# One shared attention chain for batches 2 and 3, four additions moved to VectorE, the last 12 tiles accumulated in PSUM and copied by ScalarE

## The chip, the cores and the metric

The kernel runs on one core of a Trainium2 chip. The metric is the device time of the execution in microseconds. The chip's engines run side by side, each through its own list of instructions in the written order: TensorE (matmuls, PE in the profile), VectorE (DVE), ScalarE (ACT), GpSimd (POOL) and SyncE (SP), which here only issues transfers. They wait for each other by semaphores.

## The reference

For each of 4 batches `x` is 1024 rows by 1024 columns, float32. The rows fall into 8 blocks of 128.

```
r[b,n]   = sum over the 128 rows of block n of x[b]            (8 x 1024 per batch)
keys     = r @ Wk.T, divided by its root mean square, times rms_weight
attn     = softmax over the 8 blocks of keys . cond[1]
P[b]     = (attn @ r) @ Wo.T                                    (one row of 1024 per batch)
y        = x + P[b]
out      = x + (y - mean(y)) / sqrt(var(y) + 1e-6) * gamma + beta
```

With the row's mean and inverse deviation `s`, out = x * A + C, where A = 1 + s * gamma and C = s * gamma * P - s * mean * gamma + beta. A and C are of low rank: for one tile both come out of a matmul with few terms.

## The kernel before

A tile is 128 rows by 1024 columns, one block; there are 32, tile t being block t % 8 of batch t / 8. All of `x` is brought into SBUF (`X`), with the two weight matrices first staged in the places of batches 2 and 3 and transposed into `WkT` and `WoT`. The results overwrite `X` and are stored two tiles at a time.

**The chain of a batch** makes P. `sums` (TensorE, four parts a batch, into `psB`), `r_copy` (ScalarE), `sums_t` (transposes), `rt_copy` (VectorE), `keys` and `values` (TensorE, four parts of 16 matmuls each: the values are r @ Wo.T, weighted afterwards), `kk_sum` (ScalarE), `score` (VectorE), `rows` (TensorE), then a string of operations on one partition: `row_a`, `key_rms` (ScalarE), `row_b`, `softmax_exp` (ScalarE), `row_c`; `attn_col` (TensorE) and `col_a` (VectorE) spread the weights, `p_rows` (TensorE) makes P on 128 partitions and in columns, and `p_copy` (ScalarE) puts it into `Pb`, which holds two batches. From P's columns `col_b` (VectorE), `c_rows` (TensorE) and `rc_copy` (VectorE) make the rows of C.

**The statistics.** For each tile GpSimd's `add_p` writes x + P into one of two places of `x2` and waits, from tile 2 on, until ScalarE's `square` has read the place it writes. `square` subtracts the mean (`neg_mu`, from `rowsum` of each tile and the sum of P) and sums the squares. After each four tiles `first_rstd` (ScalarE) takes a first inverse root by logarithm and exponential, and `stats(g)` on GpSimd, ten small dependent operations, refines it and splits it into bfloat16 parts `SM`. `stats` of group g stands behind `add_p` of tile 4g+4, the first one behind tile 3 and the last at the end.

**The output.** `stat_rows` (TensorE) transposes `SM`, `lt_copy` (VectorE) puts it into `LT`, and then each tile takes a pair of matmuls into `psA` (`a_tile`), a multiply on VectorE, a pair into `psC` (`c_tile`) and an addition on VectorE. In the loops over t on TensorE and VectorE the `a` side of tile t comes before the `c` side of tile t-1. `a_tile` waits until the multiply before has read `psA`, `c_tile` until the addition before has read `psC`. `stat_rows` for the next four tiles stands behind the last `a_tile` of a group and stops TensorE until the statistics are there.

**What sets the order.** Every engine's list is written out by hand. On TensorE and VectorE the steps of the chains are put at places: place 2t is between the `a` side and the `c` side of step t, place 2t+1 is behind it. `START` is the place at which a batch's chain begins, `TE` and `VE` are the steps' distances from it. So attention for batch 2 (`attn_col` and `col_a` at 15 and 14, `p_rows` at 16) is at tiles 7 and 8, and for batch 3 at tiles 15 and 16. On ScalarE the steps are put behind the square of a tile (`R_AT`, `KK_AT`, `RMS_AT`, `EXP_AT`, `P_AT`), and one row sum follows each square, but for the tiles in `NO_SUM` (none) and `TWO_SUMS`. An engine that reaches a step too early stands still there with all that is written behind it.

Lines in the profile: L279 is `add_p`, L290 to L313 `stats`, L337 `rowsum`, L371 `p_copy`, L385 `square`, L506 `rt_copy`, L530 to L542 `row_b`, L551 the last operation of `row_c`, L588 `lt_copy`, L592 the multiply, L597 the addition; on TensorE L673 `sums`, L692 `keys` and `values`, L727 P's rows, L761 both pairs of a tile.

## Time and profile before

| | |
|---|---|
| runs | 177.11, 177.21, 176.95 us; median 177.11 |
| profiled execution | 177.01 us |
| its span | 175.3 us |
| mean granted TensorE clock | 0.802 |
| busy: TensorE, VectorE | 145.1 us (83%), 114.7 us (65%) |
| busy: ScalarE, GpSimd | 101.1 us (58%), 95.6 us (55%) |
| chain that ended last | GpSimd 30%, TensorE 26%, DMA 11%, ScalarE 10%, issue 10%, VectorE 6% |

The span runs from the first to the last instruction. The page's slices show transfers at their full rate up to about 61 us. The tile loop fills what lies behind.

### The profile page before, as it was taken

The page shows a single profiled execution, that of the slowest core. Times are in us where ns is not written, and L with a number is a line of the kernel's source. Part 1 is how long each engine was busy: PE and PEld are TensorE (multiplying, and loading weights), DVE is VectorE, ACT ScalarE, POOL GpSimd, SP SyncE. Part 2 cuts the span into 40 slices and gives each one's busy share as a digit, 9 for nine tenths or more (in the row PEclk, how much of TensorE's full clock was granted, in tenths as well). Part 3 has the DMA queues.
Part 4 walks back from the last instruction along what each step waited for, and adds up shares of the span by engine and source line. Part 5 has one row for each costly group of instructions (what it writes and reads, how often), then busy time and mean ns, then how long its engine had stood idle before and what let it go on. Part 6 is the DMA issues. An engine that isn't in the chain of part 4 may idle for free.

```text
span 175.3 us, 3353 instructions
## 1 busy us (share of the span) xinstructions
PE 145.1 (83%) x1249; PEld 63.1 (36%) x1249; DVE 114.7 (65%) x191; ACT 101.1 (58%) x209; POOL 95.6 (55%) x134
## 2 busy tenths in 40 slices
PE   3896998998989796999999799973979588878860
PEld 1233897986335422442323442421413001111100
DVE  0340745473220466677959899989489899998972
ACT  2094864445789369999695987968081562510000
POOL 7200000000496798899896589989079989740000
PEclk9999999999699997599999789996555555555555
DMA  3999999999999970060614235516032554345556
GB/s 151 407 417 413 409 407 409 408 410 405 406 409 405 408 306 2 4 241 0 239 78 165 103 140 239 201 44 239 0 147 112 222 210 199 152 196 203 239 225 253
DMA packets 10831, 42.17 MB, mean 241 GB/s; under 512 B 552, under 2 KB 576, under 8 KB 10816
## 3 DMA queue, kind: packets, MB, share of 16 engines
q1 hardware_dynamic: 10816, 41.96, 60.0%
q8 instruction: 10, 0.16, 0.4%
q14 instruction: 5, 0.04, 0.1%
HBM read 25.18 MB, written 16.78 MB: 239 GB/s over the span
## 4 chain that ended last, share of the span: by engine, by line
POOL 30%; PE 26%; DMA 11%; ACT 10%; issue 10%; DVE 6%; SPq 4%; POOLq 0%; DVEq 0%; ACTq 0%
POOL x L279 23%; DMA X<-in_L_cond_Wo_dram 11%; PE psB L692 8%; PE psC L761 5%; DVE X L597 5%; PE psB L673 4%; ACT x L385 4%; SPq L224 3%; ACT rowjunk L337 2%; PE psA L782 2%; PE psC L782 2%; ACT Pb L371 1%; PE psA L761 1%; PE ps L749 1%; PE psA L727 1%
## 5 line engine op out<-in xcount | busy, mean ns | idle before, releaser
L279 POOL TENSOR_TENSOR x<-X,Pb 128x1024 f32<-128x1024 f32 x32 | 74.9, 2368 | 49.3 <-ACT Pb L371 49.3
L385 ACT ACTIVATE x<-x,negmu 128x1024 f32<-128x1024 f32 x32 | 36.6, 1144 | 16.3 <-POOL x L279 16.0
L597 DVE TENSOR_TENSOR X<-X,psC 128x1024 f32<-128x1024 f32 x32 | 39.0, 1218 | 8.8 <-PE psC L761 7.9
L592 DVE TENSOR_TENSOR X<-X,psA 128x1024 f32<-128x1024 f32 x32 | 38.9, 1215 | 2.6 <-PE psA L761 2.5
L337 ACT ACTIVATE rowjunk<-X 128x1024 bf16<-128x1024 f32 x32 | 33.6, 1050 | 7.5 <-DMA X<-in_x_dram 7.2
L761 PE MATMUL psC<-ROWS,LT 96*128 96x512 bf16 x64 | 27.8, 529 | 9.9 <-DVE X L597 9.9
L761 PE MATMUL psA<-ROWS,LT 96*128 96x512 bf16 x64 | 26.9, 515 | 2.4 <-DVE LT L588 0.8
L673 PE MATMUL psB<-X,ones 128*32 128x512 f32 x128 | 17.0, 646 | 1.6 <-DMA X<-in_x_dram 1.6
L692 PE MATMUL psB<-WkT,rT 128*32 128x256 f32 (+1 forms) x320 | 17.2, 352 | 0.0
L692 PE MATMUL psB<-WoT,rT 128*32 128x256 f32 (+1 forms) x320 | 16.3, 339 | 0.0
L761 PEld LDWEIGHTS psC<-ROWS,LT 96*128 96x128 bf16 x64 | 4.7, 109 | 28.3 <-issue 27.9
L761 PEld LDWEIGHTS psA<-ROWS,LT 96*128 96x128 bf16 x64 | 4.8, 107 | 21.5 <-issue 16.1
L692 PEld LDWEIGHTS psB<-WkT,rT 128*32 128x32 f32 x320 | 9.4, 112 | 5.5 <-issue 2.6
L692 PEld LDWEIGHTS psB<-WoT,rT 128*32 128x32 f32 x320 | 9.5, 109 | 4.7 <-issue 2.7
L782 PE MATMUL psA<-identF,X 128*128 128x128 f32 x64 | 8.6, 277 | 1.2 <-DMA X<-in_L_cond_Wo_dram 0.7
L793 PE MATMUL psC<-ROWS 96*128 96x512 bf16 x22 | 7.0, 483 | 2.9 <-POOL ROWS L248 2.9
L506 DVE COPY rT<-psB 128x128 f32<-128x128 f32 x8 | 1.9, 285 | 10.5 <-PE psB L683 10.5
L605 DVE COPY WoT<-psC 128x512 f32<-128x512 f32 x8 | 5.2, 686 | 4.8 <-PE psC L782 4.8
L782 PE MATMUL psC<-identF,X 128*128 128x128 f32 x64 | 8.3, 273 | 0.0
L605 DVE COPY WkT<-psC 128x512 f32<-128x512 f32 x8 | 5.2, 685 | 4.2 <-PE psC L782 4.1
L782 PEld LDWEIGHTS psA<-identF,X 128*128 128x128 f32 x64 | 6.9, 140 | 2.2 <-DMA X<-in_L_cond_Wo_dram 1.0
L782 PEld LDWEIGHTS psC<-identF,X 128*128 128x128 f32 x64 | 7.2, 140 | 0.0
(115 smaller groups left out, 143.3 us busy)
## 6 DMA issues: line engine op xcount, KB each, us to landing
X<-in_x_dram SPq DMA_DIRECT2D x8, 2048.0 KB, 23.5
out_dram<-X SPq DMA_DIRECT2D x15, 1024.0 KB, 4.0
X<-in_L_cond_Wk_dram SPq DMA_DIRECT2D x4, 1024.0 KB, 16.2
X<-in_L_cond_Wo_dram SPq DMA_DIRECT2D x4, 1024.0 KB, 20.2
out_dram<-X SPq DMA_DIRECT2D x2, 512.0 KB, 2.8
x<-in_L_cond_ln_gamma_dram SPq DMA_DIRECT2D x1, 4.0 KB
x<-in_L_cond_ln_beta_dram SPq DMA_DIRECT2D x1, 4.0 KB
x<-in_cond_dram SPq DMA_DIRECT2D x1, 4.0 KB
```

The source lines that it names most:

```text
L224: sp.dma_start(stage(at)[:, k0:k0 + 3:2, :], dram[:, k0:k0 + 3:2, :]).then_inc(landed[m], 16)
L279: pool.tensor_tensor(x2[:, t % 2, :], X[:, t * H:(t + 1) * H], Pb[:, (t // NT % 2) * H:(t // NT % 2 + 1) * H], ALU.add).then_inc(x2_done, 1)
L337: act.activation(rowjunk[:, :], x_tile(b, j), ACT.Copy, scale=-1.0 / H, accum_out=negx[:, bass.ds(b * NT + j, 1)]).then_inc(rowsum_done, 1)
L385: act.activation(x2[:, j % 2, :], x2[:, j % 2, :], ACT.Square, bias=negmu[:, bass.ds(b * NT + j, 1)], accum_out=sqs[:, bass.ds(b * NT + j, ...
L592: dve.tensor_tensor(x_tile(b, j), x_tile(b, j), psA[:, :], ALU.mult).then_inc(mult_done, 1)
L597: dve.tensor_tensor(x_tile(b, j), x_tile(b, j), psC[:, :], ALU.add).then_inc(final_done, 1)
L605: dve.tensor_copy(WT[:, 4 * h:4 * h + 4, k * P:(k + 1) * P], psC[:, h * HALF:(h + 1) * HALF].rearrange("p (c k) -> p c k", c=4)).then_inc( ...
L673: last = mm(psB[32 * q:32 * q + 32, 0:HALF], ones[:, 3 - i:35 - i], X[:, at:at + HALF], start=(i == 0), stop=(i == NT // 2 - 1))
L692: last = mm(psB[32 * q:32 * q + 32, at + lo:at + lo + n], rT[:, c, :], WT[:, c, k:k + n], start=(c == 0), stop=(c == HC - 1))
L761: last = mm(ps[:, f * HALF:(f + 1) * HALF], LT[:, j // G, (j % G) * P:(j % G + 1) * P], ROWS[0:K3, at + f * HALF:at + (f + 1) * HALF], sta ...
L782: last = nc.tensor.transpose(ps[:, c * P:(c + 1) * P], X[:, at:at + P], identF[:, :])
L793: mm(psC[:, 0:HALF], ROWS[0:K3, 0:P], ROWS[0:K3, 0:HALF], start=True, stop=True)
```

## The change

- `CHAINS` has three chains: batch 0, batch 1, and batches 2 and 3 in one. The shared chain collects eight parts of sums into one `psB`, takes `sums_t`, `rt_copy`, `keys`, `values`, `score`, `rows`, `row_a`, `row_b` once for both batches, and has two attention columns, two `p_rows`, two `col_b`, two `c_rows` and two `rc_copy`. Its `attn_col` and `col_a` are at place 23, `p_rows` at 24 and 29.
- Batch 1's P goes in two halves through one half of `psB` (`p_rows_half`, `p_copy_half`), so that batch 2's sums can start in the other. Its `row_b`, `row_c` and `col_a` stand at places 0, 1 and 2, behind the first multiplies; before, all of them but the last stood ahead of multiply 0.
- The last operation of `row_c` is a `tensor_tensor` with its factor in PSUM instead of a `tensor_scalar`.
- x + P for tiles 0 to 3 is made by VectorE (`head_add`) into the places of the last four tiles of `X`; the load of these tiles waits for the four squares. GpSimd's additions begin with tile 4.
- `stats` stays on GpSimd for groups 0 (behind tile 5) and 1 (behind tile 7). Groups 2 to 7 are on VectorE, group g behind step 4g-2, with the intermediate values in PSUM.
- Tiles 20 to 31 (`LATE`) are built in one of three places `psB`, `psA`, `psC`: `late_a` writes A, VectorE multiplies by x into the same place (`mult_late`), `late_c` adds C onto it by accumulating, and ScalarE copies the place out to `X` (`evac`), four tiles behind its squares. From the fourth late tile on, `late_a` waits for the copy three tiles back.
- On ScalarE tiles 0 to 3 have no row sum behind them and tiles 4 and 5 two.

```diff
-        START = {1: -10, 2: 4, 3: 20}
-        TE = dict(sums_t=-1, keys=1, values=6, rows=8, sums=8, attn=11, p_rows=12, c_rows=17)
-        VE = dict(rt_copy=-1, score=6, row_a=7, row_b=8, row_c=9, col_a=10, col_b=15, rc_copy=18)
-        R_AT = {1: 0, 2: 4, 3: 13}
-        KK_AT = {1: 3, 2: 10, 3: 18}
-        RMS_AT = {1: 3, 2: 11, 3: 20}
-        EXP_AT = {1: 3, 2: 13, 3: 20}
-        P_AT = {1: 6, 2: 14, 3: 22}
-        NO_SUM, TWO_SUMS = (0, 4), (8, 8)
+        CHAINS = ((0,), (1,), (2, 3))
+        ROW_BASE = (0, 16, 32)
+        AROW_DONE = (9, 9, 11)
+        COL_A_DONE = (11, 11, 15)
+        PP_DONE = 17
+        COL_B_DONE = (16, 32, 53, 58)
+        PE_AT = {1: dict(values=(-2, -1, -1, 0), attn=2, p_rows=(3, 5), c_rows=(9,)),
+                 2: dict(sums=(0, 4, 6, 7, 8, 9, 10, 11), sums_t=13, keys=(15, 16, 17, 18), values=(19, 20, 21, 22),
+                         rows=20, attn=23, p_rows=(24, 29), c_rows=(26, 34))}
+        DVE_AT = {1: dict(row_b=0, row_c=1, col_a=2, col_b=(6,), rc_copy=(10,)),
+                  2: dict(rt_copy=14, score=19, row_a=20, row_b=21, row_c=22, col_a=23, col_b=(25, 31),
+                          rc_copy=(28, 38))}
+        ACT_AT = {1: dict(r_copy=1, kk=3, rms=4, exp=5, v=5, p=(6,)),
+                  2: dict(r_copy=10, kk=13, rms=13, exp=14, v=15, p=(15, 17))}
+        NO_SUM, TWO_SUMS = (0, 1, 2, 3), (4, 5)
...
+            sp.wait_ge(sq_done, HEAD)
             load_x(3, 1)
-            with sp.Fori(0, B * NT // 2 - 1) as i:
+            with sp.Fori(0, LATE // 2) as i:
                 sp.wait_ge(final_done, 2 * i + 2)
                 sp.dma_start(out_dram[:, bass.ds(2 * i, 2), :],
                              X[:, bass.ds(2 * i * H, 2 * H)].rearrange("p (n h) -> p n h", h=H)).then_inc(stored, 16)
+            for t in range(LATE, B * NT - 2, 2):
+                sp.wait_ge(evac_done, t + 2 - LATE)
+                sp.dma_start(out_dram[:, t:t + 2, :],
+                             X[:, t * H:(t + 2) * H].rearrange("p (n h) -> p n h", h=H)).then_inc(stored, 16)
             for t in range(B * NT - 2, B * NT):
-                sp.wait_ge(final_done, t + 1)
+                sp.wait_ge(evac_done, t + 1 - LATE)
                 sp.dma_start(out_dram[:, t, :], X[:, t * H:(t + 1) * H]).then_inc(stored, 16)
...
-            for t in range(B * NT):
+            pool.wait_ge(p_ready, 1)
+            for t in range(HEAD, B * NT):
                 if t % NT == 0:
                     pool.wait_ge(p_ready, t // NT + 1)
                 add_p(t)
-                if t == G - 1:
+                if t == HEAD + 1:
                     stats(0)
-                if t > G and t % G == 0:
-                    stats(t // G - 1)
-            stats(B * NT // G - 1)
+                if t == NT - 1:
+                    stats(1)
...
+            def kk_sum(c):
+                act.wait_ge(k_done, c + 1)
+                if c == 2:
+                    act.wait_ge(x2_done, NT - HEAD)
+                act.activation(Pb[:, bass.ds((c % 2) * H, QK)], psB[:, 0:QK], ACT.Square,
                                accum_out=st[:, 1:2]).then_inc(kk_summed, 1)
-            def key_rms(b):
-                act.wait_ge(row_step, ROW_STEPS * b + 1)
-                act.activation(sc[1], sc[0], ACT.Ln).then_inc(row_act, 1)
-                act.wait_ge(row_act, 4 * b + 1)
-                act.activation(sc[2], sc[1], ACT.Exp, scale=-0.5).then_inc(row_act, 1)
-            def softmax_exp(b):
-                act.wait_ge(row_step, ROW_STEPS * b + 7)
-                act.activation(sc[6], sc[5], ACT.Exp, accum_out=sc[7][:, 0:1]).then_inc(row_act, 2)
...
+            def p_copy_half(b, h):
+                act.wait_ge(pb_psum, 2 * b + h + 1)
+                if h:
+                    act.wait_ge(pt_psum, b + 1)
+                act.activation(Pb[:, bass.ds((b % 2) * H + h * HALF, HALF)], psB[:, HALF:H], ACT.Copy,
+                               accum_out=sumP[:, 4 * b + h:4 * b + h + 1]).then_inc(p_ready if h else p_half_copied, 1)
...
+            def evac(t):
+                act.wait_ge(c_ready, t + 1)
+                act.activation(x_tile(*divmod(t, NT)), late_slots[(t - LATE) % 3][:, :], ACT.Copy).then_inc(evac_done, 1)
...
+                    if t == at["p"][0]:
+                        if c == 1:
+                            p_copy_half(1, 0)
+                            p_copy_half(1, 1)
+                        else:
+                            p_copy(2)
+                    if c == 2 and t == at["p"][1]:
+                        p_copy(3)
                 for _ in range(0 if t in NO_SUM else 2 if t in TWO_SUMS else 1):
                     if summed < B * NT:
                         rowsum(*divmod(summed, NT))
                         summed += 1
+                if t - 4 >= LATE:
+                    evac(t - 4)
+            for t in range(B * NT - 4, B * NT):
+                evac(t)
...
+            def row_c(c):
+                done, after = row_ops(c)
+                n = len(CHAINS[c])
+                dve.wait_ge(row_act, 4 * c + 4)
+                step = 8
+                if n == 2:
+                    done(dve.reduce_sum(sc[7][:, 0:n], sc[6].rearrange("o (g k) -> o g k", g=n), AX.X))
+                    after(step)
+                    step += 1
+                done(dve.reciprocal(inv[:, 0:n], sc[7][:, 0:n]))
+                after(step)
+                for g in range(n):
+                    dst = arow[g].rearrange("o (q u i) -> o q u i", q=4, u=2)[:, :, :, 4 * g:4 * g + 4]
+                    src = by_batch(sc[6], n)[:, g, :, :].unsqueeze(1).broadcast_to([1, 4, 2, 4])
+                    by = inv[:, g:g + 1].unsqueeze(2).unsqueeze(3).broadcast_to([1, 4, 2, 4])
+                    done(dve.tensor_tensor(dst, src, by, ALU.mult))
+            def col_a(c):
+                done, _ = row_ops(c)
+                dve.wait_ge(acol_psum, c + 1)
+                for g in range(len(CHAINS[c])):
+                    done(dve.tensor_copy(attn[g][:, 0:P], psum_attn[g]))
+                    done(dve.tensor_tensor(acol[:, 4 * g:4 * g + 4], qmask[:, :], psum_attn[g][:, 0:4], ALU.mult))
...
+            def head_add(j):
+                dve.wait_ge(p_ready, 1)
+                dve.wait_ge(w_psum, 4 * HC)
+                dve.tensor_tensor(head_tile(j), x_tile(0, j), psA[:, :], ALU.add).then_inc(y0_done, 1)
             def mult(b, j):
                 dve.wait_ge(a_ready, b * NT + j + 1)
                 dve.tensor_tensor(x_tile(b, j), x_tile(b, j), psA[:, :], ALU.mult).then_inc(mult_done, 1)
+            def mult_late(t):
+                slot = late_slots[(t - LATE) % 3]
+                dve.wait_ge(a_ready, t + 1)
+                dve.tensor_tensor(slot[:, :], x_tile(*divmod(t, NT)), slot[:, :], ALU.mult).then_inc(mult_done, 1)
+            def stats(g):
+                at = slice(g * G, (g + 1) * G)
+                done = lambda ins: ins.then_inc(stat_step, 1)
+                after = lambda n: dve.wait_ge(stat_step, STAT_STEPS * g + n)
+                dve.wait_ge(r0_step, 2 * (g + 1))
+                after(0)
+                dve.wait_ge(lt_psum, g)
+                done(dve.tensor_scalar(dv, sqs[:, at], 1.0 / H, EPS, ALU.mult, ALU.add))
+                after(1)
+                done(dve.tensor_tensor(dn1, dv, r0[:, at], ALU.mult))
+                after(2)
+                done(dve.tensor_tensor(dn2, dn1, r0[:, at], ALU.mult))
+                after(3)
+                done(dve.tensor_scalar(dn1, dn2, -0.5, 1.5, ALU.mult, ALU.add))
+                after(4)
+                done(dve.tensor_tensor(dRM[:, :, 0], dn1, r0[:, at], ALU.mult))
+                after(5)
+                done(dve.tensor_tensor(dRM[:, :, 1], dRM[:, :, 0], negmu[:, at], ALU.mult))
+                after(6)
+                part = lambda i: SM[:, :, 0:18].rearrange("p t (v i j) -> p t v i j", i=3, j=3)[:, :, :, i, :]
+                rep = lambda ap: ap.unsqueeze(3).broadcast_to([P, G, 2, 3])
+                done(dve.tensor_copy(part(0), rep(dRM)))
+                after(7)
+                done(dve.tensor_tensor(dRMd, dRM, part(0)[:, :, :, 0], ALU.subtract))
+                after(8)
+                done(dve.tensor_copy(part(1), rep(dRMd)))
+                after(9)
+                done(dve.tensor_tensor(part(2), rep(dRMd), part(1), ALU.subtract))
...
+            for j in range(HEAD):
+                head_add(j)
             rt_copy(1)
             rc_copy(0)
             score(1)
...
+            row_a(1)
             lt_copy(0, 0)
             for t in range(B * NT):
                 b, j = divmod(t, NT)
-                mult(b, j)
+                if t < LATE:
+                    mult(b, j)
+                else:
+                    mult_late(t)
                 if t % G == G - 1 and t + 1 < B * NT:
                     lt_copy(*divmod((t + 1) // G, NG))
                 chain_steps(2 * t)
-                if t:
+                if 0 < t <= LATE:
                     add(*divmod(t - 1, NT))
                 chain_steps(2 * t + 1)
-            add(B - 1, NT - 1)
+                if t % G == G - 2 and POOL_STATS <= (t + 2) // G < B * NT // G:
+                    stats((t + 2) // G)
...
+            def p_rows_half(b, h):
+                pe.wait_ge(row_step, ROW_BASE[b] + COL_A_DONE[b])
+                pe.wait_ge(v_copied, b + 1)
+                if h:
+                    pe.wait_ge(p_half_copied, 1)
+                p_row(b, 2 * h, HALF, p_halves)
+                pe.wait_ge(p_halves, 2 * b + h + 1)
+                p_row(b, 2 * h + 1, HALF + QK, pb_psum)
+                if h:
+                    p_cols(b)
...
+            def late_a(t):
+                k = t - LATE
+                slot = late_slots[k % 3]
+                pe.wait_ge(lt_ready, t // G + 1)
+                if k == 0:
+                    pe.wait_ge(p_ready, B)
+                elif k == 1:
+                    pe.wait_ge(mult_done, LATE)
+                elif k == 2:
+                    pe.wait_ge(final_done, LATE)
+                else:
+                    pe.wait_ge(evac_done, k - 2)
+                j = t % NT
+                for f in range(2):
+                    last = mm(slot[:, f * HALF:(f + 1) * HALF], LT[:, j // G, (j % G) * P:(j % G + 1) * P],
+                              ROWS[0:K3, f * HALF:(f + 1) * HALF], start=True, stop=False,
+                              skip_group_check=True)
+                last.then_inc(a_ready, 1)
+            def late_c(t):
+                slot = late_slots[(t - LATE) % 3]
+                pe.wait_ge(mult_done, t + 1)
+                j = t % NT
+                for f in range(2):
+                    last = mm(slot[:, f * HALF:(f + 1) * HALF], LT[:, j // G, (j % G) * P:(j % G + 1) * P],
+                              ROWS[0:K3, H + f * HALF:H + (f + 1) * HALF], start=False, stop=True,
+                              skip_group_check=True)
+                last.then_inc(c_ready, 1)
...
             for t in range(B * NT):
                 b, j = divmod(t, NT)
-                a_tile(b, j)
-                if t % G == G - 1 and t + 1 < B * NT:
+                if t < LATE:
+                    a_tile(b, j)
+                else:
+                    late_a(t)
+                if t % G == G - 1 and t < LATE:
                     stat_rows(*divmod((t + 1) // G, NG))
                 chain_steps(2 * t)
-                if t:
+                if 0 < t <= LATE:
                     c_tile(*divmod(t - 1, NT))
+                elif t > LATE:
+                    late_c(t - 1)
+                if t % G == G - 1 and LATE < t < B * NT - 1:
+                    stat_rows(*divmod((t + 1) // G, NG))
                 chain_steps(2 * t + 1)
-            c_tile(B - 1, NT - 1)
+            late_c(B * NT - 1)
```

## Rows read from the trace of the kernel before

**Rows 1.** Windows: stretch, busy of PE, PEld, DVE, ACT, POOL; clock; DMA share; GB/s

```profile
63.00:121.00 58.00, 51.01 (x463) 19.84 (x456) 46.88 (x76) 48.95 (x105) 50.27 (x59) 0.90 0.34 135
121.00:158.00 37.00, 30.12 (x96) 7.46 (x96) 31.90 (x37) 15.11 (x30) 26.60 (x39) 0.50 0.39 157
158.00:175.30 17.30, 9.79 (x20) 1.35 (x18) 12.21 (x11) 0.00 (x0) 0.00 (x0) 0.50 0.57 228
...
70.00:80.00 10.00, 9.54 (x84) 4.15 (x88) 6.61 (x14) 9.59 (x20) 8.75 (x13) 0.75 0.27 107
```

**Rows 2.** Chain that ended last: shares by line; then start, length, what

```profile
POOL x L279 23%; DMA X<-in_L_cond_Wo_dram 11%; PE psB L692 8%; PE psC L761 5%; DVE X L597 5%; PE psB L673 4%; ACT x L385 4%; SPq L224 3%; ACT rowjunk L337 2%; PE psA L782 2%; PE psC L782 2%; ACT Pb L371 1%; PE psA L761 1%; PE ps L749 1%; PE psA L727 1%
...
169.92 1.02 PE psC L761 x2
170.97 1.22 DVE X L597
```

**Rows 3.** Groups of the page: operation, count | busy, mean ns | idle

```profile
L279 POOL TENSOR_TENSOR x<-X,Pb 128x1024 f32<-128x1024 f32 x32 | 74.9, 2368 | 49.3 <-ACT Pb L371 49.3
L385 ACT ACTIVATE x<-x,negmu 128x1024 f32<-128x1024 f32 x32 | 36.6, 1144 | 16.3 <-POOL x L279 16.0
L597 DVE TENSOR_TENSOR X<-X,psC 128x1024 f32<-128x1024 f32 x32 | 39.0, 1218 | 8.8 <-PE psC L761 7.9
L592 DVE TENSOR_TENSOR X<-X,psA 128x1024 f32<-128x1024 f32 x32 | 38.9, 1215 | 2.6 <-PE psA L761 2.5
L337 ACT ACTIVATE rowjunk<-X 128x1024 bf16<-128x1024 f32 x32 | 33.6, 1050 | 7.5 <-DMA X<-in_x_dram 7.2
```

**Rows 4.** Timeline, TensorE: start, us, engine, line, tiles, count, [idle before]

```profile
79.22 0.60 PE L761 MATMUL psA<-ROWS,LT 96*128 96x512 bf16 x2
79.75 1.07 PE L692 MATMUL psB<-WkT,rT 128*32 128x256 f32 x16
...
94.91 1.47 PE L727 MATMUL psB<-Pb,attn 32*128 32x256 f32 x8
...
123.18 2.54 PE L727 MATMUL psB<-Pb,attn 32*128 32x256 f32 x8
...
126.52 1.01 PE L761 MATMUL psC<-ROWS,LT 96*128 96x512 bf16 x2
...
127.33 1.06 PE L761 MATMUL psA<-ROWS,LT 96*128 96x512 bf16 x2
```

**Rows 5.** Timeline of the first tiles, 46 to 80 us

```profile
46.15 9.37 POOL L279 TENSOR_TENSOR x<-X,Pb 128x1024 f32<-128x1024 f32 x4 [40.15 <-ACT Pb L371]
...
51.26 0.49 DVE L506 COPY rT<-psB 128x128 f32<-128x128 f32 x2 [5.26 <-PE psB L683]
...
64.16 1.22 DVE L592 TENSOR_TENSOR X<-X,psA 128x1024 f32<-128x1024 f32 x1 [1.13 <-PE psA L761]
...
68.99 1.00 ACT L371 ACTIVATE Pb<-psB 128x1024 f32<-128x1024 f32 x1
...
75.44 0.23 POOL L313 TENSOR_TENSOR SM<-RMd,SM 128x24 bf16<-128x24 f32 x1
...
79.86 1.22 DVE L592 TENSOR_TENSOR X<-X,psA 128x1024 f32<-128x1024 f32 x1 [0.73 <-PE psA L761]
```

**Rows 6.** Timeline, small VectorE operations of the chains

```profile
59.28 0.19 DVE L530 SCALAR_TENSOR_TENSOR ps<-ps,ROWS 1x8 f32<-1x8 f32 x1 [0.47 <-ACT ROWS L362]
...
61.26 1.32 DVE L551 TENSOR_SCALAR ROWS<-ROWS 1x32 f32<-1x32 f32 x1
...
88.63 0.25 DVE L542 TENSOR_SCALAR ROWS<-ps 1x8 f32<-1x8 f32 x1
...
118.24 2.33 DVE L551 TENSOR_SCALAR ROWS<-ROWS 1x32 f32<-1x32 f32 x1
```

**Rows 7.** Timeline, GpSimd's additions that waited for P of batches 2 and 3

```profile
98.20 2.38 POOL L279 TENSOR_TENSOR x<-X,Pb 128x1024 f32<-128x1024 f32 x1 [3.36 <-ACT Pb L371]
...
127.95 2.36 POOL L279 TENSOR_TENSOR x<-X,Pb 128x1024 f32<-128x1024 f32 x1 [5.10 <-ACT Pb L371]
```

352 lines of the change are left out of this document (204 added, 148 removed).

## The prediction

> **What bounds the kernel now.** I read the page's busy shares and 40 slices first, then the windows, the chain of waits and the timeline. The windows show two regimes [rows 1]. From 63 to 121 us VectorE, ScalarE and GpSimd are each busy about 47 to 50 of 58 us; from 121 us VectorE is busy 31.9 of 37 us, and from 158 us it and TensorE are alone. In the chain GpSimd's additions hold the largest share, 23%, and at its end stands a ring of VectorE addition, 1.2 us, and `psC` matmuls, 1.0 us [rows 2]. The groups give the loads: 32 additions of 2.37 us on GpSimd, 64 tile operations of 1.22 on VectorE, 32 squares and 32 row sums on ScalarE [rows 3]. So there are two near-equal bounds: GpSimd leads with additions and statistics and is done by 158 us, VectorE needs two operations per tile throughout. To gain, the change has to shorten both and keep each fed.
>
> Span 175.3 us against the profiled execution's own 177.01: 1.7 us lie around the span, and I sum in span time. The runs' median is 177.11, 0.1 above.
>
> **The change, part by part.** I follow each engine's written order, starting each instruction when its engine and its releaser are free. Start to start, a VectorE tile operation is 1.15 us, a row sum 1.05, a square 1.15 (1.25 before its sum is read), a GpSimd addition 2.35 [rows 3]. At full clock a matmul pair of a tile, or the four last-place matmuls of an attention row, keep TensorE 0.55 and 0.5 us, one part of keys, values or sums 1.0 [rows 4].
>
> *Head and first tiles.* Four additions on VectorE replace four on GpSimd: 4 x 1.15 from 46.1 us, under the 5.3 us that VectorE waits before `rt_copy(1)` at 51.3 [rows 5], so they cost nothing there. Squares 0 to 3 then follow at ScalarE's pace and end near 53, `stats(0)` near 56.3, and tile 0's multiply, behind `rows(1)` and one part of values on TensorE, starts at 59.7 against 64.2 [rows 5]. That is 4.5 us of lead, and I give it back at once: `row_b(1)` now stands behind multiply 0, `row_c(1)` (63.1) before multiply 1, and the two halves of P pass one after another through half of `psB` (65.9; copy 66.2; second half and columns 69.2). P of batch 1 is ready at 69.9, where it was at 70.1 [rows 5]. ScalarE then has a row sum, square 7 and the first root, so `stats(1)` again starts near 72.8 and ends at 75.6 on GpSimd. TensorE waits there for it, and tile 4's multiply starts at 79.4 (before 79.9 [rows 5]). GpSimd has finished one tile fewer than before.
>
> *Tiles 4 to 10.* VectorE takes `stats` for groups 2 to 7: ten dependent operations of 0.19 to 0.25 us like those of `row_b` [rows 6], 0.22 from start to start, 2.25 us, 13.5 in all. The walk gives multiplies 5, 6, 7, 8, 9, 10 at 83.1, 86.6, 91.7, 95.5, 98.6 and 101.9: 7 multiplies, 7 additions (16.1), one group of statistics, two small copies, `rt_copy`, `score`, `row_a`, `row_b` (6.1 together) and about 4.4 of waits for TensorE, which now also carries all eight sums parts. `row_b(2)` ends at 106.0.
>
> *The wait inside tile 10.* `stats(3)` follows `row_b(2)` on VectorE. ScalarE, stopped at its place 13 for keys and row sums of the shared chain, can only then do exponential 0.2, row sum 1.05, square 15 1.25, two roots 0.6, some 0.1 of waking: 3.25 us of idle VectorE, with TensorE held behind at `stat_rows`. Bounds: 0 if ScalarE were ahead, 5.1 as the longest stop of GpSimd for this chain now [rows 7]. I take the sum, 3.25. Multiply 11 starts at 111.5.
>
> *The shared chain.* It saves one `rt_copy`, `score`, `row_a`, `row_b` on VectorE (some 2.6 us), eight parts of keys and values (8 us) on TensorE, and the stretching of the last `row_c` operation, which took 1.32 and 2.33 us beside GpSimd's additions where `L542`, with its input in PSUM, took 0.25 [rows 6]. I take 0.25 for each new small operation, as all have an operand in PSUM; the other end, a wait for GpSimd's addition each time, is 2.35. Behind that row: the Trainium skill's "SBUF — State Buffer" (section "SBUF: two separate sides") describes one port pair that VectorE, in a mode that uses two ports or with two SBUF inputs, and GpSimd lock for a whole instruction. By this rule, with which the two long rows agree, the new operations escape, and the sum is the same as by `L542`; a lock on each of the ten in one group would make that group up to 23.5 instead of 2.25 us.
> What the sharing costs is time: attention for batch 2 sits at place 24 (tile 12), where it sat at tile 8. Multiply 11, copy, `values`, `row_c(2)`, addition 10, two attention columns, `col_a(2)` lead to 116.0; P rows 1.4, P columns 0.6, copy 1.1 [rows 4, 5]: P of batch 2 at 119.3. GpSimd has ended addition 15 at about 96.5 and stands idle 23 us, where it stood 3.4 before batch 2 and 5.1 before batch 3 [rows 7].
>
> *Tiles 12 to 19.* After that GpSimd runs its last 16 tiles with no statistics: 37.6 us, plus about 1 where squares 18 and 19 are late behind P's copy of batch 3. `stats(4)`, at the end of tile 14, needs square 19: ready at 132.4 while VectorE arrives at 126.6, 5.9 us idle (0 if P of batch 2 comes 6 us sooner, 8 if 2 us later). From 132.4: statistics 2 x 2.25, two `lt_copy` 0.9, `col_b(3)` 1.15, `rc_copy` 0.7, multiplies 15 to 19 and additions 14 to 18, 10 x 1.15: 18.75 in all, so multiply 20 starts at 151.15.
>
> *Last 12 tiles.* Here 12 additions leave VectorE (12 x 1.15 = 13.8, nearly what its statistics add) for ScalarE, which has the 1.0 us copies as in `L371` [rows 5] beside squares of 1.15, 2.15 against GpSimd's 2.35 per tile, so they hide until tile 31. Two ends for a late tile: 1.2 us (VectorE, or a ring of three places: 0.6 + 1.2 + 0.6 + 1.0 + waking 0.4 = 3.8 over 3), or 1.75 at half clock, as two pairs then take 1.7 us [rows 4]. I take 1.2. Multiply 20, addition 19, multiplies 21 and 22, `stats(6)`, multiply 23, `lt_copy`, a wait for the `a` pair, multiplies 24 to 26, `stats(7)`: 151.15 + 4 x 1.15 + 2.25 + 1.15 + 0.45 + 0.7 + 3 x 1.2 + 2.25 = 166.15. Square 31 and its root are ready at 160, so they don't bind. Then multiply 27 1.15, copy 0.45, `a` pair 0.7, four multiplies 5.0 (173.45), the last `c` 0.7, its copy 1.05, and the tail of 3.1 us that follows the last tile now (172.2 to 175.3): 178.3.
>
> The sum: 178.3 + 1.7 = **180.0 us**, 3 more than the profiled 177.01. Seen as a balance from tile 4: before, VectorE needs 92.3 us to its end (79.9 to 172.2); after, about 77.5 of work, 16 of waits that are named above or for TensorE, and 2.2 more for `c` and copy behind the last multiply.
>
> **Rivals.**
> A, the gain arrives. For it: VectorE's work from tile 4 falls (12 additions and a chain's steps against 13.5 us of statistics) and GpSimd is relieved of six statistics groups (16.5 us) and four additions. If the waits at tiles 10 and 14 (3.25 + 5.9) do not come about, because TensorE's parts overlap better and ScalarE reaches place 13 just in time, 178.3 - 9.15 + 1.7 = 170.9. Against: the exponential to square 15 is serial on one engine whatever its arrival.
>
> B, the clock, slower still. In the stretch from 121 us the granted clock is 0.50 to the end, with TensorE busy 30.1 of 37 us, and 0.75 from 70 to 80 [rows 1]. The change adds long idle times of TensorE by my walk: 70 to 75.6, 105 to 111.5, 128 to 134. At half clock the work behind each costs its 1.0 us parts and 0.55 pairs nearly twice: 1.8 at tile 3 and 4, 2.4 at values and P rows (1.47 against 2.54 us for P [rows 4]), and 0.5 for each of 7 late tiles, so up to 7.7: 187.7 if all, 184 if half. It decides once two of these hold. The Trainium skill's "TensorE: Matmul & The Clock Gate" (part 1) says that a gate halves the array's clock when the engine has been less busy; the rows at 0.50 agree, and by it the time would be B's, 184, not 180.
>
> C, no change: relief and waits cancel, 176.7 to 177.4. It needs just one of the waits, 3.1 us, to go.
>
> **Chances.** The forecast (177.5 to 182.5) 0.40, B (above) 0.24, A 0.28, C 0.08. A difference under 0.2% is about what this measurement can't tell from none. Range: 172.0 leaves out the lower third of A, 186.0 the worst of B. Slower 0.64, same 0.08, faster 0.28.
>
> **What would show it.** Multiply 4 near 79.4; GpSimd idle some 20 us before its 13th addition, released by the copy of P; VectorE idle over 3 us before the statistics of group 3 and over 5 before those of group 4; late multiplies 1.2 to 1.3 us apart. It is wrong if P of batch 2 is ready by 113, or if ScalarE does not stand at `kk_sum(2)`.

## The result, and the profile after

The changed kernel takes 205.82 us (median of 4 runs, 204.98 to 206.65), the kernel before 177.03 in the same job: 1.163 times the time (95% interval 1.157 to 1.169). The forecast was 180.0 us with a range to 186. The sign was right, the size was missed by 25.8 us, and the time lies outside the range. Executions of one kernel can lie up to 2.3% apart; where they do, the figure given for it is the median of those within 1.5% of its fastest.

The profiled execution took 206.65 us, its span is 204.9. In the changed kernel L307 is the addition of x + P, L365 the row sum, L441 the square, L455 the copy of a late tile, L696 and L736 multiply and addition, L701 the multiply of a late tile, L711 to L731 the statistics on VectorE; on TensorE L819 is `sums`, L838 `keys` and `values`, L876 P's rows, L919 `stat_rows`, L931 the pairs of the first 20 tiles, L955 and L965 the pairs of a late tile. In the other kernels the numbers are shifted; there the tiles and shapes tell the operation. The page's groups that answer to [rows 3] (operation, count | busy us, mean ns | idle before, releaser):

```profile
L307 POOL TENSOR_TENSOR x<-X,Pb 128x1024 f32<-128x1024 f32 x28 | 65.3, 2358 | 93.5 <-ACT Pb L406 66.4
L365 ACT ACTIVATE rowjunk<-X 128x1024 bf16<-128x1024 f32 x32 | 33.6, 1050 | 7.8 <-DMA X<-in_x_dram 7.5
L441 ACT ACTIVATE x<-x,negmu 128x1024 f32<-128x1024 f32 x28 | 31.9, 1140 | 4.6 <-POOL x L307 4.5
L736 DVE TENSOR_TENSOR X<-X,psC 128x1024 f32<-128x1024 f32 x20 | 24.4, 1218 | 11.5 <-PE psC L931 11.2
L696 DVE TENSOR_TENSOR X<-X,psA 128x1024 f32<-128x1024 f32 x20 | 24.3, 1216 | 10.4 <-PE psA L931 10.3
L455 ACT ACTIVATE X<-psB 128x1024 f32<-128x1024 f32 x4 | 4.1, 1023 | 17.3 <-PE psB L965 17.3
L711 DVE TENSOR_SCALAR ps<-sqs 128x4 f32<-128x4 f32 x6 | 1.0, 164 | 20.1 <-ACT r L451 20.0
L819 PE MATMUL psB<-X,ones 128*32 128x512 f32 x128 | 20.4, 739 | 1.8 <-DMA X<-in_x_dram 1.8
```

Of these lines only the last is dearer than before; in the kernel before it reads

```profile
L673 PE MATMUL psB<-X,ones 128*32 128x512 f32 x128 | 17.0, 646 | 1.6 <-DMA X<-in_x_dram 1.6
```

The other operations cost what they cost: the addition 2358 ns against 2368, the square 1140 against 1144. For them the loss is all in the right-hand column. Idle time before GpSimd's additions rose from 49.3 to 93.5 us, VectorE now stands 20 us before its statistics (L711), and a copy (L455) that did not exist before waits 17.3 us.

The windows of [rows 1], of the changed kernel (same columns):

```profile
63.00:121.00 58.00, 42.05 (x281) 12.54 (x281) 33.92 (x67) 28.32 (x62) 21.53 (x19) 0.72 0.26 103
121.00:158.00 37.00, 24.74 (x81) 8.34 (x79) 22.91 (x44) 24.14 (x49) 25.50 (x11) 0.50 0.22 86
158.00:204.90 46.90, 23.91 (x79) 7.13 (x79) 24.71 (x48) 20.62 (x30) 11.73 (x6) 0.57 0.45 179
```

No engine is near full: in the first stretch VectorE, ScalarE and GpSimd fell from 47 to 50 us of work to 34, 28 and 22. The granted clock fell from 0.90 to 0.72. The kernel is bound by waits.

The longest waits (engine, line <- who ended it: us in total, times, longest):

```profile
POOL x L307 <- ACT x L441: 27.1, 9, 10.9
DVE ps L711 <- ACT r L451: 20.0, 4, 6.7
ACT X L455 <- PE psB L965: 17.3, 3, 11.1
```

The longest waits of the first and the third, and half of the second's 20.0 us, belong to one circle. The timeline shows it for the last groups of tiles (start, us, engine, line, tiles, [idle before]; what lies between is left out, as in the later timelines):

```profile
163.77 1.22 DVE L701 TENSOR_TENSOR psB<-X,psB 128x1024 f32<-128x1024 f32 x1
165.66 1.06 PE L965 MATMUL psB<-ROWS,LT 96*128 96x512 bf16 x2
166.76 1.02 ACT L455 ACTIVATE X<-psB 128x1024 f32<-128x1024 f32 x1 [11.06 <-PE psB L965]
167.68 1.14 ACT L441 ACTIVATE x<-x,negmu 128x1024 f32<-128x1024 f32 x1
...
168.98 6.95 POOL L307 TENSOR_TENSOR x<-X,Pb 128x1024 f32<-128x1024 f32 x3 [10.86 <-ACT x L441]
...
173.59 0.17 DVE L711 TENSOR_SCALAR ps<-sqs 128x4 f32<-128x4 f32 x1 [4.75 <-ACT r L451]
...
175.57 1.22 DVE L701 TENSOR_TENSOR psB<-X,psB 128x1024 f32<-128x1024 f32 x1
...
179.10 1.02 ACT L455 ACTIVATE X<-psB 128x1024 f32<-128x1024 f32 x1 [5.54 <-PE psB L965]
...
193.47 1.02 ACT L455 ACTIVATE X<-psA 128x1024 f32<-128x1024 f32 x1 [5.54 <-PE psA L965]
```

ScalarE's list has the copy of tile t-4 ahead of the square of tile t+1. At 155.7 it reached the copy of tile 20, which can only be made after tile 20's multiply (163.77) and `c` pair (165.66). Square 25 stood behind it, GpSimd behind square 25 with its two places full (10.86 us), and the statistics of group 6 (tiles 24 to 27; 173.59) behind square 27. Multiply 24 needs them, and in VectorE's list they stand ahead of multiply 23 (175.57) already. So the next tiles were started only when the last ones had been finished. The turn is made once more: the copy of tile 23 waits 5.54 us (179.10), and squares 28 to 31, which `stats(7)` needs, stand behind it. The copy of tile 27 waits 5.54 us as well (193.47), but behind the last square, where it holds up no statistics.

The milestones of forecast and kernel, in span time. The first four columns are the starts of VectorE's instruction, `stats(g)` being its first operation:

| | multiply 4 | stats(4) | multiply 20 | stats(7) | span |
|---|---|---|---|---|---|
| forecast | 79.4 | 132.4 | 151.15 | 163.9 | 178.3 |
| changed kernel | 85.87 | 143.73 | 163.77 | 187.96 | 204.9 |
| late by | 6.5 | 11.3 | 12.6 | 24.1 | 26.6 |

Of the 26.6 us, 12.6 have come up by multiply 20, 11.4 between it and `stats(7)`, 2.5 behind. Up to multiply 20 the delay comes in places where TensorE stopped and then ran at 1.2 GHz: 5.54 us idle before 79.60, then sums parts of 1.94; 6.40 idle before 118.03, then a part of values of 1.94 and P rows of 2.54 where the forecast had 1.0 and 1.4. The granted clock is 0.50 from 79.6 to 85 us and from 118 to 126 us, and was 0.57 from 63 to 76 us already.

```profile
79.60 0.61 PE L919 MATMUL ps<-identB,SM 128*32 128x128 bf16 x8 [5.54 <-POOL SM L341]
80.47 1.94 PE L819 MATMUL psB<-X,ones 128*32 128x512 f32 x8
...
115.90 0.17 DVE L711 TENSOR_SCALAR ps<-sqs 128x4 f32<-128x4 f32 x1 [3.21 <-ACT r L451]
...
118.03 0.61 PE L919 MATMUL ps<-identB,SM 128*32 128x128 bf16 x8 [6.40 <-DVE SM L731]
118.89 1.94 PE L838 MATMUL psB<-WoT,rT 128*32 128x256 f32 x16
...
123.84 2.54 PE L876 MATMUL psB<-vv,attn 32*128 32x256 f32 x8
```

That was a reading, and so was the circle; the runs tested both.

### The profile page after: what moved, and what is told of

Same layout as the page of the kernel before. It is cut to its first block, busy times and chain, and to the rows that moved or that the text cites. A ratio compares the mean times of both kernels' runs of the same rounds, so it can differ in the third digit from the quotient of the medians.

```text
span 204.9 us, 3005 instructions
## 1 busy us (share of the span) xinstructions
PE 145.1 (71%) x1109; PEld 62.0 (30%) x1109; DVE 110.4 (54%) x234; ACT 110.2 (54%) x215; POOL 74.0 (36%) x70
## 4 chain that ended last, share of the span: by engine, by line
PE 48%; ACT 16%; DVE 16%; DMA 10%; issue 4%; SPq 3%; POOL 1%; ACTq 0%; POOLq 0%; DVEq 0%
PE psB L838 10%; DMA X<-in_L_cond_Wo_dram 10%; PE psB L819 7%; PE psC L931 7%; ACT x L441 7%; PE psB L876 4%; ACT X L455 4%; DVE X L736 4%; PE psA L931 3%; ACT rowjunk L365 3%; SPq L247 2%; PE psA L981 2%; PE ps L919 2%; PE psC L981 1%; DVE X L696 1%
## 5 line engine op out<-in xcount | busy, mean ns | idle before, releaser
L307 POOL TENSOR_TENSOR x<-X,Pb 128x1024 f32<-128x1024 f32 x28 | 65.3, 2358 | 93.5 <-ACT Pb L406 66.4
L365 ACT ACTIVATE rowjunk<-X 128x1024 bf16<-128x1024 f32 x32 | 33.6, 1050 | 7.8 <-DMA X<-in_x_dram 7.5
L441 ACT ACTIVATE x<-x,negmu 128x1024 f32<-128x1024 f32 x28 | 31.9, 1140 | 4.6 <-POOL x L307 4.5
L736 DVE TENSOR_TENSOR X<-X,psC 128x1024 f32<-128x1024 f32 x20 | 24.4, 1218 | 11.5 <-PE psC L931 11.2
L919 PE MATMUL ps<-identB,SM 128*32 128x128 bf16 x64 | 4.7, 296 | 36.3 <-DVE SM L731 30.8
L696 DVE TENSOR_TENSOR X<-X,psA 128x1024 f32<-128x1024 f32 x20 | 24.3, 1216 | 10.4 <-PE psA L931 10.3
L819 PE MATMUL psB<-X,ones 128*32 128x512 f32 x128 | 20.4, 739 | 1.8 <-DMA X<-in_x_dram 1.8
L931 PE MATMUL psC<-ROWS,LT 96*128 96x512 bf16 x40 | 17.5, 534 | 3.7 <-DVE X L736 3.7
L931 PE MATMUL psA<-ROWS,LT 96*128 96x512 bf16 x40 | 16.9, 516 | 1.3 <-DVE X L696 1.1
L919 PEld LDWEIGHTS ps<-identB,SM 128*32 128x32 bf16 x64 | 2.6, 124 | 41.4 <-DVE SM L731 35.0
L455 ACT ACTIVATE X<-psB 128x1024 f32<-128x1024 f32 x4 | 4.1, 1023 | 17.3 <-PE psB L965 17.3
L838 PE MATMUL psB<-WoT,rT 128*32 128x128 f32 (+1 forms) x256 | 12.9, 344 | 0.0
L838 PE MATMUL psB<-WkT,rT 128*32 128x128 f32 (+1 forms) x256 | 12.8, 346 | 0.0
L711 DVE TENSOR_SCALAR ps<-sqs 128x4 f32<-128x4 f32 x6 | 1.0, 164 | 20.1 <-ACT r L451 20.0
L838 PEld LDWEIGHTS psB<-WkT,rT 128*32 128x32 f32 x256 | 7.2, 114 | 5.4 <-issue 2.3
L838 PEld LDWEIGHTS psB<-WoT,rT 128*32 128x32 f32 x256 | 7.2, 113 | 4.2 <-issue 2.6
L931 PEld LDWEIGHTS psA<-ROWS,LT 96*128 96x128 bf16 x40 | 3.3, 114 | 13.7 <-issue 12.7
```

Of the source, the lines that this page charges most:

```text
L307: pool.tensor_tensor(x2[:, t % 2, :], X[:, t * H:(t + 1) * H], Pb[:, (t // NT % 2) * H:(t // NT % 2 + 1) * H], ALU.add).then_inc(x2_done, 1)
L365: act.activation(rowjunk[:, :], x_tile(b, j), ACT.Copy, scale=-1.0 / H, accum_out=negx[:, bass.ds(b * NT + j, 1)]).then_inc(rowsum_done, 1)
L441: act.activation(y, y, ACT.Square, bias=negmu[:, bass.ds(b * NT + j, 1)], accum_out=sqs[:, bass.ds(b * NT + j, 1)]).then_inc(sq_done, 1)
L455: act.activation(x_tile(*divmod(t, NT)), late_slots[(t - LATE) % 3][:, :], ACT.Copy).then_inc(evac_done, 1)
L696: dve.tensor_tensor(x_tile(b, j), x_tile(b, j), psA[:, :], ALU.mult).then_inc(mult_done, 1)
L736: dve.tensor_tensor(x_tile(b, j), x_tile(b, j), psC[:, :], ALU.add).then_inc(final_done, 1)
```

## The experiments

Each ratio is against the kernel before, run in the same job.

**Edits of the changed kernel: the circle, the clock, the place of the statistics.**

`copies_eight_back`: ScalarE's copies stand eight tiles back instead of four, so that none of squares 24 to 27 stands behind one.

```diff
-                if t - 4 >= LATE:
-                    evac(t - 4)
-            for t in range(B * NT - 4, B * NT):
+                if t - 8 >= LATE:
+                    evac(t - 8)
+            for t in range(B * NT - 8, B * NT):
                 evac(t)
```

> The changed kernel with ScalarE's copy of a late tile standing eight tiles behind its squares instead of four (copy 20 behind square 28, not behind square 24). Theory (order on ScalarE): in the changed kernel ScalarE stands 11.1 us before copy 20 with square 25 queued behind it, so squares 27 and 31, and with them the statistics of groups 6 and 7, wait for VectorE's own late tiles in a circle; with eight, the statistics of group 6 start when VectorE arrives (168.8 instead of 173.6) and those of group 7 near 181 instead of 188: 198.8 us, 197 to 201. Rival (GpSimd's additions are simply late because P of batch 2 is): the copies' place makes no difference, 205 to 206.5.

Measured 196.85 us, ratio 1.112 (1.107 to 1.117): 9.0 us less. GpSimd goes through five additions without a stop, where it stood 10.86 us:

```profile
155.98 11.61 POOL L307 TENSOR_TENSOR x<-X,Pb 128x1024 f32<-128x1024 f32 x5 [0.51 <-ACT x L441]
```

`stats(6)` and `stats(7)` no longer wait; from multiply 20 (164.01) to `stats(7)` (178.19) pass 14.2 us instead of 24.2, the forecast having 12.75. The circle is shown, and so is its size.

`tensore_kept_busy`: matmuls whose result nobody reads, put where TensorE stops. No value of the kernel changes.

```diff
+            WARM = {3: 14, 7: 10, 11: 34, 15: 26}
+            WARM_LATE = {23: 14, 27: 12}
...
+                if t in WARM:
+                    pe.wait_ge(final_done, t - 1)
+                    warm(WARM[t])
```

> The changed kernel with matmuls whose result nobody reads, put where TensorE stands before the statistics' transposes: 14, 10, 34 and 26 of them behind the a pairs of tiles 3, 7, 11 and 15, 14 and 12 behind the c pairs of tiles 22 and 26. Theory (clock): TensorE's half clock after each of these stops costs 12 to 15 us in all; with the matmuls the parts of sums behind the first stop take 1.0 instead of 1.87 us, P's rows 1.4 instead of 2.5, the late tiles 1.2 instead of 1.7: 195 us, 191 to 199, with a granted clock over 0.85 from 76 to 158 us. Rival (the waits themselves set the time, TensorE has slack in them): 204 to 207 although the clock rises.

Measured 198.42 us, ratio 1.122 (1.117 to 1.126): 7.4 less, with more work on TensorE. The windows of 76 to 121 us, first of the changed kernel, then of this one (the clock is the first number behind the brackets):

```profile
76.00:100.00 24.00, 17.00 (x104) 4.32 (x108) 14.71 (x29) 15.76 (x34) 18.53 (x18) 0.71 0.22 88
100.00:121.00 21.00, 14.60 (x152) 4.93 (x145) 13.40 (x32) 6.24 (x16) 2.16 (x1) 0.83 0.25 101
```

```profile
76.00:100.00 24.00, 21.70 (x163) 6.81 (x165) 16.92 (x31) 15.40 (x32) 20.76 (x18) 0.96 0.23 89
100.00:121.00 21.00, 20.23 (x169) 8.59 (x161) 14.07 (x36) 6.88 (x17) 0.00 (x0) 1.00 0.26 101
```

Multiply 4 comes at 82.91 (85.87), multiply 20 at 156.29 (163.77): 7.5 of the 12.6 us. From 121 to 158 us the clock is only 0.61, and the matmuls behind the `c` pairs of tiles 22 and 26 won nothing: the end comes 7.6 us earlier, as multiply 20 had. The waits before the statistics are what they were (3.21, 6.68, 4.75 and 5.38 us), so the time up to multiply 20 came back with the clock and not by shorter waits there.

`statistics_on_gpsimd`: the changed kernel with all statistics on GpSimd, behind the last addition of their group (`POOL_STATS = 8`, `stats(t // G)` wherever `t % G == G - 1`).

> The changed kernel with the statistics of all groups on GpSimd, each right behind the addition of the group's last tile. Theory (waits): each VectorE group of statistics starts at the end of a wait for ScalarE or close to one, so it is the 2.75 us on GpSimd in place of 2.05 on VectorE at the same point of the chain, and VectorE only idles more: 204 to 208 us. Rival (VectorE's load, 12.3 us of statistics, is what costs): it falls by 8 us or more, to 198 or less.

Measured 204.86 us, ratio 1.159 (1.154 to 1.163). With the shared chain, and at these places, it makes next to no difference which engine does them: GpSimd's wait for P of batch 2, 26.45 us long in the changed kernel, has room for them (9.34 are left of it here). First the changed kernel, then this one:

```profile
128.62 9.30 POOL L307 TENSOR_TENSOR x<-X,Pb 128x1024 f32<-128x1024 f32 x4 [26.45 <-ACT Pb L406]
```

```profile
126.68 9.29 POOL L307 TENSOR_TENSOR x<-X,Pb 128x1024 f32<-128x1024 f32 x4 [9.34 <-ACT Pb L406]
```

The places are one addition earlier than in the kernel before, and GpSimd waits 41.7 us in all for the roots at them. For group 3 it has to be so, since addition 16 needs a P that TensorE makes behind the transposes of `stats(3)`; the later place for the other groups was not tried.

`after_eight_busy`: the first two edits together (without the matmuls behind the `c` pairs of tiles 22 and 26).

> The changed kernel with both repairs: copies eight tiles back, and matmuls nobody reads at TensorE's stops behind the a pairs of tiles 3, 7, 11 and 15 (14, 10, 34, 26). Theory: the two costs stand in different stretches, the clock before tile 20 (7.5 us, tile 20's multiply at 156.3 for 163.8) and the circle behind it (9 us), so they add: 189.5 us, 187.5 to 191.5. Rival (both feed the same late additions on GpSimd): under 12 us together, 194 or more.

Measured 186.7 us (185.73 and 187.74; the other two executions took 188.96 and 189.94), ratio 1.055 (1.047 to 1.063). 19.1 us are back where 9.0 + 7.4 = 16.4 were expected from the parts, so the two causes are different ones and add, or somewhat more than that.

**One part at a time.** What follows takes the parts apart, from both ends.

`separate_chains`: the changed kernel with the kernel before's own chains for batches 2 and 3. Batch 1's places, its P in one piece, the last operation of `row_c` and the order of the row sums are the old ones too; what is called own chains below means all of this.

```diff
-        CHAINS = ((0,), (1,), (2, 3))
+        START = {1: -10, 2: 4, 3: 20}
+        TE = dict(sums_t=-1, keys=1, values=6, rows=8, sums=8, attn=11, p_rows=12, c_rows=17)
+        VE = dict(rt_copy=-1, score=6, row_a=7, row_b=8, row_c=9, col_a=10, col_b=15, rc_copy=18)
```

> The changed kernel without its shared chain: batches 1, 2 and 3 have the chains and places of the kernel before; the four head additions on VectorE, the statistics of groups 2 to 7 on VectorE, the two first groups' places on GpSimd, and the late tiles in three PSUM places with copies four tiles back are those of the change. Theory: the shared chain's late P of batch 2 (128.5 against 98 us) and the TensorE stops it makes are the largest share; tile 20 then comes at about 136 to 140 as before instead of 163.8, and the circle of the late tiles (some 41 us from tile 20 to the end) stays: 179 us, 175 to 185. Rival (statistics on VectorE and the late tiles cost most by themselves): 192 or more.

Measured 197.06 us, ratio 1.115 (1.113 to 1.118). This fell: I expected 179 and that the late P of the shared chain was the largest share; the rival, 192 or more, held. Without the shared chain 20 of the 29 us remain. Multiply 20 came at 154.43, and behind it the circle turned as before. The waits of VectorE before the last two groups of statistics, and of ScalarE for the sums:

```profile
DVE ps L648 <- ACT r L423: 9.8, 2, 5.1
ACT RB L367 <- PE psB L757: 14.0, 4, 10.4
```

The second was not in the forecast; the next run shows where it comes from.

`before_statistics_vectore`: the kernel before, and only the statistics of groups 2 to 7 moved to VectorE (group g behind step 4g-2).

> The kernel before with one part alone: the statistics of groups 2 to 7 on VectorE, at the steps at which the changed kernel has them. Theory (serial waits): VectorE, held at step 4g-2 for the group's square and root, holds the chain steps and TensorE behind it, where GpSimd let it run to the end of the group; six groups cost 1 to 2.5 us each: 183 to 190. Rival (as the statistics' engine made no difference beside the shared chain, it makes none here): 175 to 179.

Measured 191.61 us in one execution and 195.15 to 195.40 in the other three, against 177.23, so there is no interval; the loss is 14 to 18 us, more than the 6 to 13 expected. The timeline, of one of the three, shows why ten operations of 0.17 to 0.19 us cost so much (TensorE, VectorE, ScalarE):

```profile
91.38 0.16 DVE L577 RECIPROCAL ROWS<-ROWS 1x1 f32<-1x1 f32 x1 [1.38 <-ACT ROWS L383]
91.57 2.06 DVE L581 TENSOR_SCALAR ROWS<-ROWS 1x32 f32<-1x32 f32 x1
93.67 0.17 DVE L642 TENSOR_SCALAR ps<-sqs 128x4 f32<-128x4 f32 x1
...
95.81 0.61 PE L827 MATMUL ps<-identB,SM 128*32 128x128 bf16 x8 [5.38 <-DVE SM L662]
...
96.67 1.94 PE L751 MATMUL psB<-X,ones 128*32 128x512 f32 x8
...
100.22 1.94 PE L751 MATMUL psB<-X,ones 128*32 128x512 f32 x8
...
102.22 0.60 ACT L361 ACTIVATE RB<-psB 128x512 f32<-128x512 f32 x1 [10.47 <-PE psB L751]
```

In the kernel before GpSimd began this group (2, tiles 8 to 11) at 85.10 and TensorE transposed it at 90.49. On VectorE it stands behind the chain's `row_c`, which itself waits for ScalarE: it begins at 93.67. TensorE stands 5.38 us, comes back at 1.2 GHz with the sums (granted clock 0.50 from 95.8 to 102 us, 1.00 from 86 to 91), and ScalarE waits 10.47 us for them. Multiply 8 comes at 103.16 where it came at 95.46. The Trainium skill's "TensorE: Matmul & The Clock Gate" (part 1) says that activity is what releases the gate; the 1.94 us parts behind the stop, against about 1.07 before it, agree. The edit moves the engine and the place in the order together; a later place on VectorE was not tried.

`own_chains_stats_gpsimd`: `separate_chains` with the statistics back on GpSimd, the fourth corner of a square.

> The kernel before with the head additions and the late tiles with copies four back; own chains, all statistics on GpSimd. It closes a square with the changed kernel (205.8), statistics on GpSimd beside the shared chain (204.9) and own chains with statistics on VectorE (197.1). Theory (two parts that each stop the same engines at the same tiles): head -2, late circle +6, so 181 us, 179 to 184; then the shared chain alone costs 24 us and the VectorE statistics alone 16, together only 25. Rival (parts add): 196 or more.

Measured 180.63 us, ratio 1.020 (1.016 to 1.023). All four corners have the additions in the head and the late tiles with copies four back:

| | statistics on GpSimd | on VectorE |
|---|---|---|
| own chains | 180.63 | 197.06 |
| shared chain | 204.86 | 205.82 |

Alone, the shared chain costs 24.2 us and VectorE's statistics 16.4; together 25.2. The 24.2 contain the earlier place of the statistics on GpSimd: it waits 41.7 us for the roots there, and 8.5 in the upper left corner, where they stand one addition later. By the traces each opens the same sort of hole (TensorE stopped at `stat_rows`, then slow; P late; GpSimd idle), and the second finds the hole already there. Which of the two is "the" cause can't be said: taking away either alone gives little (9 or 1 us), taking away both gives 25.

`before_late_four` and `before_late_eight`: the kernel before with only the late tiles in three PSUM places, copies four or eight back.

> The kernel before with one part of the change, its last 12 tiles in three PSUM places with ScalarE's copies four tiles behind its squares; chains, statistics and head as before. Theory (order on ScalarE): the circle of copies, squares, statistics and late tiles takes the 41 us from tile 20 to the end that it takes in the changed kernel; from 138.75 this gives 181 to 186 us. Rival (the late part is sound and the rest of the change is the fault): 12 additions fewer on VectorE, 165 to 176.

> The same with the copies eight tiles behind. Theory: the circle is open; GpSimd's last statistics then set the time, ending near 157 as before, and four late tiles and the tail, 15 us, follow: 174 us, 171 to 177. Rival (half clock and the ring of three places cost what the additions save): 177 to 181.

Measured 183.26 us (ratio 1.034, 1.029 to 1.038) and 174.42 (0.986, 0.980 to 0.991). The same part loses 6.0 us or wins 2.8 by one number in ScalarE's order. In the first the circle stops ScalarE again, at the copies of tiles 20 and 23:

```profile
141.88 1.02 ACT L425 ACTIVATE X<-psB 128x1024 f32<-128x1024 f32 x1 [10.09 <-PE psB L877]
...
155.04 1.02 ACT L425 ACTIVATE X<-psB 128x1024 f32<-128x1024 f32 x1 [6.36 <-PE psB L877]
```

In the second the last four multiplies follow each other at the rate that the forecast had assumed (1.14 to 1.37 us apart), and TensorE's clock is up, 0.87 from 158 us on:

```profile
160.63 1.23 DVE L636 TENSOR_TENSOR psC<-X,psC 128x1024 f32<-128x1024 f32 x1 [0.70 <-PE psC L867]
161.77 1.22 DVE L636 TENSOR_TENSOR psB<-X,psB 128x1024 f32<-128x1024 f32 x1
162.99 1.23 DVE L636 TENSOR_TENSOR psA<-X,psA 128x1024 f32<-128x1024 f32 x1
164.36 1.23 DVE L636 TENSOR_TENSOR psC<-X,psC 128x1024 f32<-128x1024 f32 x1
```

That is not so of the earlier ones, and eight back has a price of its own: the place that tile 24 needs comes free only with the copy of tile 21, behind square 29, and multiply 24 waits 3.00 us for its pair (151.01). Nor does the clock always rise: in `before_head_late_eight` below it is 0.61 from 158 us on, and the last four are 1.71, 1.71 and 1.25 us apart.

The Trainium skill's "Perfetto Trace Analysis" (section "Matmuls") advises rotating matmul groups through PSUM banks so that their evacuation overlaps the next group; with copies eight back the last four tiles agree, with four back ScalarE's order undid it.

`before_head_additions`: the kernel before with only the four additions on VectorE.

> The kernel before with one part alone: x + P of tiles 0 to 3 by VectorE, GpSimd beginning with tile 4. Theory: GpSimd has 9.4 us less to do, the first group's statistics come 3 us sooner; P of batch 1 still comes at 70, so most of it is lost again: 175 us, 173 to 177. Rival (VectorE is late for batch 1's chain by these additions): 177.5 or more.

Measured 174.95 us, ratio 0.987 (0.983 to 0.990): 2.3 us won.

**The good parts together.**

`before_head_late_eight` and `before_head_late_six`: the kernel before, with the additions in the head and the late tiles, copies eight or six back; own chains, statistics on GpSimd.

> The kernel before with the two parts that were faster by themselves: head additions and the late tiles with copies eight back. Theory: the first shortens GpSimd's lead by 2 us at its end, the second removes additions behind it, so they add: 172.3 us, 171 to 173.5, faster than both kernels. Rival (both shorten the same stretch): 174 to 175.

> The same with the copies six back: copy 20 behind square 26. Theory: tile 20's copy can start near 140 and square 26 is done about then, so ScalarE hardly waits, and places come free two squares earlier than with eight: 172 us, 170 to 174. Rival (the circle closes already at six, as copy 25 is ahead of square 31 and statistics of group 7): 175 or more.

Measured 172.8 us (0.978, 0.972 to 0.983) and 173.14 (0.979, 0.974 to 0.984): both some 2% faster than the kernel before, and not to be told apart. The windows of the second:

```profile
63.00:121.00 58.00, 48.89 (x451) 19.22 (x448) 47.88 (x79) 49.11 (x104) 49.09 (x58) 0.92 0.35 139
121.00:158.00 37.00, 28.73 (x95) 8.76 (x93) 23.62 (x26) 20.34 (x35) 25.04 (x39) 0.50 0.41 165
158.00:171.70 13.70, 6.76 (x18) 1.90 (x18) 5.24 (x5) 5.12 (x5) 0.00 (x0) 0.62 0.62 245
```

The first stretch is as full as in [rows 1]. In the second 8.3 us have left VectorE (23.62 against 31.90), and the end comes 3.6 us earlier: even here VectorE's relief in the late tiles is only partly time.

**What was left: 7 us.** `after_eight_busy` was still 6.7 us above the forecast. `after_eight_busier` adds twelve unread matmuls in the one stretch that had stayed slow (63 to 76 us; they stand ahead of `attn_col(1)`, not of the keys as the expectation says), `after_eight_busiest` more of them between the tiles from 121 us on.

```diff
                 if place == PE_AT[1]["attn"]:
+                    warm(12)
                     attn_col(1)
...
                 if 0 < t <= LATE:
+                    if t >= 12:
+                        pe.wait_ge(final_done, t - 1)
+                        warm(3)
                     c_tile(*divmod(t - 1, NT))
```

The first addition is in both, the second (and two matmuls ahead of each late pair) in `after_eight_busiest` alone.

> The changed kernel with both earlier edits (copies eight tiles back, unread matmuls where TensorE stops), and twelve more unread matmuls ahead of the second half of the keys of batch 1, where TensorE still ran at a granted clock of 0.69 between 63 and 76 us in after_eight_busy. Theory, the rest of the loss to the forecast is TensorE's half clock in that stretch and from 121 us to the end: multiply 4 comes 2 us earlier (83.9 in after_eight_busy, 81 to 82 here, 79.4 in the forecast), the time 186 to 187 us against 188.35. Rival, TensorE's clock is not what holds multiply 4: it stays at 84 or later and the time at 188 or above, with the added matmuls as pure cost.

> As after_eight_busier, and with three unread matmuls ahead of each c-row step from tile 12 on and two ahead of each late tile's first pair, so that TensorE has fewer gaps after 121 us, where it ran at 0.66 (121 to 158 us) and 0.52 (158 to 171 us) in after_eight_busy. Theory, the half clock at the end is the rest: the late multiplies come 1.2 to 1.4 us apart in place of 1.70, the clock from 121 us on is above 0.8, and the time 182 to 185 us, near the 180 of the forecast. Rival, the fillers cost as much as the clock gives back, or the end is set by waits that have nothing to do with the clock: clock above 0.8 and yet 187 us or more. If the clock doesn't rise, the run settles nothing on this.

Measured 190.31 us (1.073, 1.069 to 1.077) and 196.73 (1.112, 1.108 to 1.117). In times the rival held, and more: both are slower than the 186.7 of `after_eight_busy`. In the traces the clock did rise, to 0.99 from 63 to 76 us in the first (in the second, with the same twelve, it is 0.64 there), and in the second to 0.76 from 121 us to the end, against 0.64 and a little short of the 0.8 that the expectation asked for:

```profile
63.00:76.00 13.00, 10.76 (x50) 4.18 (x47) 5.96 (x7) 8.67 (x21) 2.26 (x9) 0.99 0.34 134
```

```profile
158.00:171.00 13.00, 10.08 (x46) 3.31 (x39) 10.34 (x19) 7.33 (x13) 8.68 (x4) 0.74 0.38 153
171.00:193.00 22.00, 14.05 (x59) 4.67 (x57) 12.23 (x21) 10.92 (x14) 0.00 (x0) 0.85 0.68 269
```

In the first, GpSimd's `stats(1)` began at 74.00, near the forecast's 72.8, and then TensorE, which had stopped 2.96 us for them, was slow again: two sums parts of 1.94, multiply 4 at 83.04 (83.92 in `after_eight_busy`, whose multiply 0 came 1.75 us later, so nothing was gained). The stop had moved, not gone. In the second the last four multiplies came 1.29 to 1.50 us apart instead of 1.71, but the fillers stood in TensorE's path before that: `stats(4)` 3.2 us and multiply 20 6.0 us later than in `after_eight_busy`. So the clock's part in the last multiplies is shown, and more fillers at these places cost more than the clock gives back. The profiled execution of `after_eight_busy` ends 8.9 us behind the forecast's span: 5.0 have come up by multiply 20 (156.11 against 151.15; multiply 0 was 1.2 late already), 2.5 lie behind `stats(7)` (16.9 us to the end against 14.4). How they divide between the slow clock and other waits stays open.

## Why the prediction was wrong

By its own steps:

- **Head and first tiles.** Right in the gain (multiply 0 at 59.16, forecast 59.7) and that it is given back. With the four additions alone multiply 0 comes at 61.97, and 2.3 us are won. The P step was mis-sized: ready at 69.9 by the forecast, its second half copied only at 73.28, with a sums part of 1.94 us and P rows of 2.49 ahead of it, both at 1.2 GHz (granted clock 0.57 from 63 to 76 us).
- **Tiles 4 to 10, and the wait inside tile 10.** Ten operations took 2.07 us from start to end (2.25). The wait was 3.21 us where the sum had 3.25: the serial string on ScalarE was the right way to count it. But the forecast treated this wait as VectorE's alone. TensorE stood 6.40 us with it, and what it did next ran at half speed.
- **The shared chain.** GpSimd's idle time before the first addition of batch 2 was forecast at 23 us and was 26.45; in `after_eight_busier`, where TensorE's clock is 0.98 from 100 to 121 us, it is 23.03. The length of this wait was right, at the clock that it assumed; P itself was there at 128.6 against 119.3, late with all that stood ahead of it.
- **Tiles 12 to 19.** The wait for square 19 was 6.68 us (5.9). `stats(4)` to multiply 20 took 20.0 us (18.75).
- **Rival B, the clock.** Its three stops were the right ones, but for the stretch from 63 us, slow before the first of them. The forecast was wrong to make it a rival instead of part of the sum: the stops that the sum itself contained are its condition. It put the part before multiply 20 at 4.2 us (1.8 + 2.4); filling the stops gave back 7.5 there, and the remaining 5 may be more of the same, which no run shows.
- **Last 12 tiles.** This step failed outright. It compared totals, copy and square 2.15 us against GpSimd's 2.35, concluded "so they hide until tile 31", and put square 31 at 160; it was read at 187.2 (173.0 with the copies eight back, although multiply 20 is as late there). The totals were right and beside the point: the copy of tile 20 stands *ahead of square 25* and can't run before tile 20 is multiplied. One line of ScalarE's list against one line of VectorE's would have shown it. The price of that order: 9.0 us by `copies_eight_back`, 8.8 by `before_late_four` against `before_late_eight`. With 1.2 us for a late tile the forecast also took full clock; the last ones were 1.71 apart, near its other end of 1.75.
- **The balance of VectorE** (77.5 us of work and 16 of waits against 92.3) counted what the statistics cost VectorE, 13.5 us, and not what they cost those behind: here the engine with the most work was a bad place for steps that others wait for. Alone, on the kernel before, this part costs 14 to 18 us.
- **The range** ended at 186 since it took the costs as terms to be added one by one. None of the bounds held a circle; it cost 9.0 us.

## What to carry to other kernels

When an operation is put into an in-order list, write beside it the latest thing it waits for and the first thing that stands behind it; if the second feeds the first, there is a circle, whatever the loads say, and one number in the order can be worth 9 us of 177. Before small steps that several engines wait for are moved, look at what will stand ahead of them: here the quicker engine (2.07 us against 2.75) was the dearer one by 14 to 18 us. Count each new stop of TensorE twice, once as the stop and once as the work behind it at 1.2 GHz, and try each part of a composite change alone before sharing it: here two parts of four were worth 4 us together once the copies stood six tiles back, and the other two cost 25.

## What the runs showed of the hardware

- TensorE came back at 1.2 GHz after stops as short as 2.64 us (before 97.41 in the changed kernel: the parts of keys behind it took 1.93, 1.20 and 1.07 us, the granted clock being 0.50 from 97.4 to 101 us and 1.00 from 92 to 94.7) and 2.96 us (`after_eight_busier`, 0.50 from 76.8 to 82 us). Extra matmuls that only fill stops made the whole kernel 7.4 us faster; further ones cost up to 10 (196.73 against 186.7 us).
- Small VectorE operations with one operand in PSUM are not stretched by GpSimd's additions. In `copies_eight_back` the ten operations of `stats(5)`, from 158.02 to 160.09, took 0.16 to 0.20 us each under GpSimd's 11.61 us of unbroken additions, whereas `TENSOR_SCALAR` with both its 1x32 tensors in SBUF took 2.06 us beside them in `before_statistics_vectore` and 2.33 in [rows 6]. The Trainium skill's "SBUF — State Buffer" (section "SBUF: two separate sides") describes one port pair held for a whole instruction; the trace agrees: the 2.06 us operation, started at 91.57, ended at 93.63, and GpSimd's addition ended at 93.60.
